# Second products with four places between TensorE and ScalarE, eleven for gathered rows, and bias products in fours

## The edit

Turned tiles (`psV`), their Gelu (`hT`) and the sums (`psY`) get four places each instead of two; the added banks are those of `psH` and `psT`. TensorE turns three halves ahead of the one that it multiplies. Gathered rows of first halves have eleven seats instead of seven; four of them are the room `stage`, whose first load of mixed weights now waits until 47 halves are turned. Six of these gathers are issued once the sums of the first half are stored and the last mixed tile of the second pass is done, ahead of the wait for the stores of all products; four more follow it (before: four behind both waits). Gathers of threes in the second pass, and the stores of their sums, are spaced by 2.5 tiles instead of 3. The sixteen bias products go in fours after tiles 36, 40, 44 and 48 of the second pass. Small tables move to rooms that are free. Scatters stay at a lag of seven turns.

```diff
-DEEP = 7
+DEEP = 11
+LAG = 7
+PLACES = 4
+BIAS_AT, BIAS_STEP = 36, 4
...
-                            seats = (i % (DEEP if kind == "first" else QUAD + 1),)
+                            seats = ((i + QUAD + 1) % DEEP if kind == "first" else i % (QUAD + 1),)
...
-                    hT = xh.rearrange("p (s k n) -> p s k n", s=2, k=KQ)
+                    hT_more = sb(main, "f_hT_more", [P, HH])
+                    hT = [a.rearrange("p (k n) -> p k n", k=KQ) for a in (
+                        xh[:, 0:HH], xh[:, HH:2 * HH], hT_more[:, :], lists_room[:, :])]
...
+                    turned = [psV[:, 0, :], psV[:, 1, :], psH[:, 0, :], psH[:, 1, :]]
+                    y_banks = [psY[:, 0, 0:D], psY[:, 1, 0:D], psT[:, 0, 0:D], psT[:, 1, 0:D]]
...
-                                    pool.wait_ge(h_mm, LT + SPACE * u)
+                                    pool.wait_ge(h_mm, LT + 5 * u // 2)
                                 for k in range(TOP):
                                     three(u, k)
 
+                            all_sums(0)
+                            pool.wait_ge(h_mm, mixed_at[-1] + 1)
+                            for n in range(DEEP - QUAD - 1):
+                                hidden(n)
                             all_products(1)
-                            all_sums(0)
-                            for n in range(QUAD):
+                            for n in range(DEEP - QUAD - 1, DEEP - 1):
                                 hidden(n)
-                            done, spread_over = QUAD, FIRST - QUAD - LATE
+                            done, spread_over = DEEP - 1, FIRST - DEEP + 1 - LATE
...
-                                if n >= FIRST + DEEP - 1:
-                                    scatter(n - DEEP + 1)
+                                if n >= FIRST + LAG - 1:
+                                    scatter(n - LAG + 1)
...
-                                wait(pe, hT_ready, m - 1)
+                                if m < PLACES:
+                                    pe.wait_ge(po_ready, 2 * LT)
+                                else:
+                                    pe.wait_ge(hT_ready, m - PLACES + 1)
...
-                                    pe.wait_ge(ya_ready, min(n - 1, FIRST))
-                                    wait(pe, yo_ready, n - 1 - FIRST)
+                                    pe.wait_ge(ya_ready, min(n - PLACES + 1, FIRST))
+                                    wait(pe, yo_ready, n - PLACES + 1 - FIRST)
...
-                            for i in range(TT):
-                                bias(i)
-                            turn_hidden(0)
+                                j = i - BIAS_AT
+                                if 0 <= j < TT and j % BIAS_STEP == 0:
+                                    for b in range(j, j + BIAS_STEP):
+                                        bias(b)
+                            for m in range(PLACES - 1):
+                                turn_hidden(m)
                             for m in range(TILES):
-                                if m + 1 < TILES:
-                                    turn_hidden(m + 1)
+                                if m + PLACES - 1 < TILES:
+                                    turn_hidden(m + PLACES - 1)
                                 contract(m)
...
-                            hidden_T(0)
+                            for m in range(PLACES - 1):
+                                hidden_T(m)
                             for m in range(TILES):
-                                if m + 1 < TILES:
-                                    hidden_T(m + 1)
+                                if m + PLACES - 1 < TILES:
+                                    hidden_T(m + PLACES - 1)
...
-                                if i >= SPACE * summed + 8 and summed < TT:
+                                if i >= 5 * summed // 2 + 8 and summed < TT:
...
+                                    else:
+                                        sp.wait_ge(hT_mm, FIRST)
```

More of the change, by code:

```diff
@@ L1533, in top3_mixture, with room @@
             with st:
-                wt = sb(st, "f_wt", [P, R, TOP, TT])
-                rows = sb(st, "f_rows", [P, TOP, TT], U32)
-                toks = sb(st, "f_toks", [P, 2, LT], U32)
+                past_keys = ctxT[:, :, :].rearrange("p k n -> p (k n)")
+                W_T, W_R = R * TOP * TT, TOP * TT
+                wt = past_keys[:, 0:W_T].rearrange("p (r k t) -> p r k t", r=R, k=TOP)
+                rows = past_keys[:, W_T:W_T + W_R].rearrange("p (k t) -> p k t", k=TOP).bitcast(U32)
+                toks = past_keys[:, W_T + W_R:W_T + W_R + 2 * LT].rearrange("p (r i) -> p r i", r=2).bitcast(U32)
+                lists_room = sb(st, "f_lists_room", [P, HH])
+                taken = [0]
+                def room(n):
+                    taken[0] += n
+                    assert taken[0] <= HH
+                    return lists_room[:, taken[0] - n:taken[0]]
                 half_toks = sb(st, "f_half_toks", [P, 2, LT], U32)
@@ L1551, in top3_mixture @@
                 tmp = carve(TOP * TT * E1).rearrange("p (k t e) -> p k t e", k=TOP, t=TT)
-                iota = sb(st, "f_iota", [P, P])
-                below_b = sb(st, "f_below_b", [P, P], BF16)
-                ones_b = sb(st, "f_ones_b", [P, P], BF16)
+                iota = room(P)
+                below_b = room(P // 2).bitcast(BF16)
+                ones_b = room(P // 2).bitcast(BF16)
                 under = carve((E1 + 1) * E1).rearrange("p (a e) -> p a e", e=E1)
                 spread = carve(2 * (E1 + 1) * E1).rearrange("p (h a e) -> p h a e", h=2, e=E1)
-                tokid = sb(st, "f_tokid", [P, TT])
-                spare = sb(st, "f_spare", [P, LT])
+                tokid = room(TT)
+                spare = room(LT)
                 dest = sb(st, "f_dest", [P, LT], U32)
-                pair = sb(st, "f_pair", [P, LT])
-                pairi = sb(st, "f_pairi", [P, 2, LT], I32)
-                first = sb(st, "f_first", [P, TT])
+                pair = room(LT)
+                pairi = room(LT).bitcast(I32).unsqueeze(1)
+                first = carve(TT)
                 OWN = PLAIN * E1 + 2 * HALVES * E1
@@ L1577, in top3_mixture @@
                 half_at = sb(st, "f_half_at", [P, HALVES])
-                over_all = sb(st, "f_over_all", [P, HALVES])
-                own = sb(st, "f_own", [P, PLAIN + HALVES])
+                over_all = half_at
+                own = room(PLAIN + HALVES)
                 pk = sb(st, "f_pk", [P, TOP, TT])
@@ L1582, in top3_mixture @@
                 part = sb(st, "f_part", [P, 2, TOP, TT], I32)
-                pdiv = sb(st, "f_pdiv", [P, TOP, TT])
-                pmod = sb(st, "f_pmod", [P, TOP, TT])
+                pdiv = pk
+                pmod = carve(TOP * TT).rearrange("p (k t) -> p k t", k=TOP)
                 at_row = carve(AR * TOP * P // 2).bitcast(F16).rearrange("p (a k n) -> p a k n", a=AR, k=TOP)
@@ L1793, in top3_mixture @@
                     xTk = sb(main, "f_xTk", [P, LT, KD, P])
+                    stage = sb(main, "f_stage", [P, 2, KD * HH])
                     y_part = xTk[:, :, :, :].rearrange("p i k n -> p i (k n)")
@@ L1801, in top3_mixture @@
                     hg = [shared[:, i * HH:(i + 1) * HH] for i in range(QUAD + 1)] + \
-                         [sel[:, i * HH:(i + 1) * HH] for i in range(DEEP - QUAD - 1)]
+                         [sel[:, i * HH:(i + 1) * HH] for i in range(2)] + \
+                         [stage[:, i // 2, i % 2 * HH:(i % 2 + 1) * HH] for i in range(DEEP - QUAD - 3)]
                     hs = spent[:, 0:2 * HH].rearrange("p (s h) -> p s h", s=2)
-                    hT = xh.rearrange("p (s k n) -> p s k n", s=2, k=KQ)
+                    hT_more = sb(main, "f_hT_more", [P, HH])
+                    hT = [a.rearrange("p (k n) -> p k n", k=KQ) for a in (
+                        xh[:, 0:HH], xh[:, HH:2 * HH], hT_more[:, :], lists_room[:, :])]
                     last = W[:, 0:TT * TOP * D].rearrange("p (i k d) -> p i k d", k=TOP, d=D)
@@ L1807, in top3_mixture @@
                     g = [a[:, 0:GR * TOP * HH].rearrange("p (s k h) -> p s k h", s=GR, k=TOP) for a in late]
-                    den = sb(main, "f_den", [P, R, TT])
+                    den = carve(R * TT).rearrange("p (r t) -> p r t", r=R)
                     b2 = att[1][7]
-                    stage = sb(main, "f_stage", [P, 2, KD * HH])
                     dwT = shared[:, QUAD * HH:QUAD * HH + TT * EP].rearrange("p (q n) -> p q n", n=P)
@@ L1815, in top3_mixture @@
                     psY = ps(main, "f1_psY", [P, 2, BANK])
+                    turned = [psV[:, 0, :], psV[:, 1, :], psH[:, 0, :], psH[:, 1, :]]
+                    y_banks = [psY[:, 0, 0:D], psY[:, 1, 0:D], psT[:, 0, 0:D], psT[:, 1, 0:D]]
                     psN, psF, psD, psP, psZ = psV[:, 0, :], psV[:, 1, :], psY[:, 0, :], psY[:, 1, :], psH
-                    bias_banks = [psT[:, 0, 0:D], psT[:, 1, 0:D], psY[:, 0, 0:D], psY[:, 1, 0:D]]
```

(58 more changed lines are left out.)

## The computation

```python
x_addr = x_flat @ P_w.T
dw1 = _route_dense(x_addr @ U1.T, K, TAU)      # [2048, 12], three weights a row
dw2 = _route_dense(x_addr @ U2.T, K, TAU)
dw3 = _route_dense(x_addr @ U3.T, K, TAU)
h = _apply_mixture(x_flat, dw1, W1)            # sum_e dw1[n,e] * (W1[e] @ x[n])
h = jax.nn.gelu(h, approximate=False)
y = _apply_mixture(h, dw2, W2)                 # sum_e dw2[n,e] * (W2[e] @ h[n])
y = y + dw3 @ b2
return x + y
```

## Where the time went without the edit

| | |
|---|---|
| median of 3 | 1184.03 us (1183.37 to 1191.17) |
| the profiled execution | 1184.64 us, its span 1182.4 us |
| busy, share of the span | PE 89%, PEld 66%, DVE 48%, ACT 34%, POOL 31% |
| mean granted TensorE clock | 0.958 |
| chain that ended last, largest lines | PE L2172 14%, PE L2118 12%, PE L2150 3% |

### Profiler output for the unedited kernel

How to read it: one execution, slowest core, us unless ns; L and a number is a source line. 1 busy time by engine, 2 the same in 40 slices (tenths; PEclk the granted TensorE clock), 3 DMA queues, 4 the chain that set the end, 5 groups by cost and what they waited for, 6 DMA issues and landing times.

```text
span 1182.4 us, 19016 instructions
## 1 busy us (share of the span) xinstructions
PE 1055.9 (89%) x5987; PEld 779.3 (66%) x5987; DVE 564.1 (48%) x1159; ACT 405.5 (34%) x803; POOL 362.7 (31%) x401
## 2 busy tenths in 40 slices
PE   7999999998999999999669999799577789889895
PEld 4888745788998886888534443333466678767663
DVE  4988767774444545776797331443222220111114
ACT  1666644332112224655134443233122233223320
POOL 1220100000121001011034442553566654666650
PEclk8999999998999999999869999999788989999998
DMA  7000050002992008500225567999887877456547
GB/s 214 1 1 0 1 176 1 1 1 65 348 344 67 1 0 293 196 0 1 79 68 197 193 201 253 312 302 377 260 269 245 275 238 237 133 191 205 168 146 289
DMA packets 92417, 187.61 MB, mean 159 GB/s; under 512 B 13821, under 2 KB 34287, under 8 KB 92348
## 3 DMA queue, kind: packets, MB, share of 16 engines
q1 hardware_dynamic: 64482, 109.97, 26.9%
q0 software_dynamic: 22416, 69.75, 19.1%
q10 hardware_dynamic: 5450, 6.95, 1.7%
HBM read 136.57 MB, written 52.17 MB: 160 GB/s over the span
## 4 chain that ended last, share of the span: by engine, by line
PE 36%; issue 5%; DMA 4%; DVE 3%; another core or an unknown queue 2%; ACT 1%; ACTq 0%; SPq 0%; POOL 0%; DVEq 0%; POOLq 0%
PE f_psY L2172 14%; PE f_psH L2118 12%; PE f_psV L2150 3%; PE f_psH L2121 2%; PE f_psY L2175 2%; DMA W<-p_d 1%; DMA p_d<-shared 1%; PE f_psT L2101 1%; DMA W<-in_f_W2T 1%; ACT a_W L2233 1%; DVE W L1694 1%; DVE f_xTk L2372 0%; PE f_psV L90 0%; DMA h_d<-a_W 0%
## 5 line engine op out<-in xcount | busy, mean ns | idle before, releaser
L2172 PE MATMUL f_psY<-W,a_W 128*128 x768 | 195.3, 400 | 42.3 <-ACT a_W L2233 17.2
L2172 PEld LDWEIGHTS f_psY<-W,a_W 128*128 128x128 f32 x768 | 145.3, 200 | 65.9 <-issue 48.4
L2118 PE MATMUL f_psH<-W,f_xTk 128*128 x384 | 176.6, 597 | 6.5 <-issue 3.2
L2118 PEld LDWEIGHTS f_psH<-W,f_xTk 128*128 128x128 f32 x384 | 67.9, 190 | 80.7 <-issue 80.4
L1736 POOL DMA_INDIRECT W<-p_d,f_rows x96 | 96.4, 1004 | 70.1 <-issue 25.3
L2233 ACT ACTIVATE a_W<-f_psV 128x512 f32<-128x512 f32 x108 | 64.1, 598 | 141.0 <-PE f_psV L2150 69.0
L2228 ACT ACTIVATE shared<-f_psH 128x512 f32<-128x512 f32 x108 | 64.4, 597 | 138.2 <-PE f_psH L2118 83.2
L1736 POOL DMA_INDIRECT shared<-h_d,f_half_toks x82 | 79.3, 967 | 72.0 <-PE f_psV L2150 21.2
L2348 DVE TENSOR_SCALAR a_W<-W,f_wt 128x512 f32<-128x512 f32 x32 | 16.0, 499 | 172.2 <-DMA W<-p_d,f_rows 102.2
L2372 DVE TENSOR_TENSOR f_xTk<-f_psY,f_xTk 128x256 f32<-128x256 f32 x47 | 19.4, 423 | 129.6 <-PE f_psY L2172 102.4
L1736 POOL DMA_INDIRECT a_W<-xn_d,f_toks x54 | 52.9, 979 | 86.3 <-PE f_psT L2101 48.9
(11 more groups left out here) (324 smaller groups left out, 1975.4 us busy)
## 6 DMA issues: line engine op xcount, KB each, us to landing
p_d<-shared SPq DMA_DIRECT2D x108, 256.0 KB
W<-in_f_W1T SPq DMA_DIRECT2D x24, 512.0 KB, 10.2
W<-in_f_W2T SPq DMA_DIRECT2D x24, 512.0 KB
m_wg<-in_m_Wg SPq DMA_DIRECT2D x16, 512.0 KB, 4.2
m_wu<-in_m_Wu SPq DMA_DIRECT2D x16, 512.0 KB, 5.9
m_wd<-in_m_Wd SPq DMA_DIRECT2D x16, 512.0 KB, 6.2
h_d<-a_W SPq DMA_DIRECT2D x32, 256.0 KB
f_stage<-in_f_W2T SPq DMA_DIRECT2D x12, 512.0 KB
```

What stands on the lines that cost most here:

```text
L2118: mm = pe.matmul(psH[:, n % 2, :], xTk[:, i, k, :], W1[c][:, e, k, :], start=k == 0, stop=k == KD - 1)
L2172: mm = pe.matmul(psY[:, n % 2, 0:D], hT[:, m % 2, k, :], W2[c][:, e, k, :], start=begin_sum, stop=end_sum)
```

## Forecast, written ahead of the run

The prediction took TensorE's waits for stalled ScalarE and GpSimd's gathers to bound the second products. It summed 25 us (first halves) + 10 us (second halves) = 35 us gained, less 2 for contention: 1151 us, range 1134 to 1172.

## On the chip

The edit hardly moved the run time (+0.28%).

The kernel after takes 1188.88 us (median; 1181.61 to 1196.04), the kernel before 1184.9 us in the same runs. The ratio is 1.0028, interval 1.0015 to 1.0042. I had said 1151 us. The profiled execution of the kernel after took 1186.4 us, its span is 1184.2 us.

What follows compares the result with a forecast made beforehand.

Steps and rivals of the forecast that it cites:

- Four places would give back the 17.2 us that TensorE waited for the Gelu, and 8 us around them: Second products: four places let ScalarE be some 6.5 us late, covering its stalls of about 5 us; 17.2 us plus 8.
- The 10.2 us wait for W2 stays: Second products: TensorE's wait of 10.2 us for the W2 loads was expected to remain after the change.
- GpSimd's last gather of first products' rows moves from 965.0 to 956: Mixed gathers from about 841: 48 + 33 gathers take 101 us, stalls some 14 us, so the last goes out at 956.
- TensorE, with ten tiles in hand, gets there at the same time, so second halves start at 968 to 970: End of first halves: TensorE arrives about when the last sums are stored, by about 966; 25 us gained.
- Of the 159 us from the first scatter to the last, 149 stay: Second halves: a gather and a scatter cost GpSimd about 2.57 us a turn, near TensorE's pace; 10 us gained.
- Moving the bias products saves 3 us more where the first products end and the second begin, mostly hidden: Join of first and second products: moving the bias products saves 3 us, mostly hidden by the W2 wait.
- The strongest other way: W2 loads and closer sums crowd full DMA queues: first products 10 us slower, TensorE waits 15 more; 1190 us, no separate chance.

## Afterwards

### Why the prediction was wrong

The main cause: from 836 to 962 us TensorE is held back by the gathers that GpSimd sends one behind the other, 1.25 us apart, and the change leaves every one of them in place (43 of hidden tiles and 48 of first products' rows in either kernel, the last at 965.0 us before and 959.8 us after; six of them go out before 830 us after). Shown by leaving 32 of them out: that took 38 us off the kernel before (1184.9 to 1146.5 us) and 39 us off the kernel after (1188.9 to 1149.5 us), and TensorE's idle time in those 126 us fell from 36 and 39 us to 10 and 12. The gathers hold TensorE back in two ways. Close together they come with hold-ups of TensorE and ScalarE; spaced to 1.45 us the hold-ups were gone from the trace, but then the rows came late and the kernel took 1183.8 us. By which path gathers hold up the other two engines is not shown, nor how the 40 us divide between the two ways. The change by its parts moved nothing: with the four places alone the ratio to the kernel before was 0.9992, with all the rest and two places 1.0003, and both intervals hold 1.

- **Four places would give back the 17.2 us that TensorE waited for the Gelu, and 8 us around them.** Wrong, and this is the step that failed. The waits went to 0.5 us, as said, but came back as waits on nothing, 38.5 us of them between 836 and 962 us (4.1 us before); TensorE's idle time there was 36.4 us before and 39.0 after. ScalarE was not slow at its own work: both engines were held at the same time, and room between two engines that stand still together covers nothing. There was a hint in the chain that ended last: 5.34 us at 919.6 put down to another core or an unknown queue, and not to ScalarE. I read it as a stall of ScalarE alone.
- **The 10.2 us wait for W2 stays.** Wrong: it vanished. It was the same kind of standstill. ScalarE had been held until 859.2 and TensorE went on at 860.3; with only a quarter of each load of W2 the kernel before still stood still for 11.2 us at one go, now put down to ScalarE.
- **GpSimd's last gather of first products' rows moves from 965.0 to 956.** Right in kind: the first gather of a hidden tile moved 10.9 us (10 said), and the last of the others went out at 959.8, 5.3 us earlier in place of 9. The 81 gathers of the loop that mixes both kinds took 115.7 us, where 101 + 14 = 115 us had been added up; the loop began at 844.1 and not at 841.
- **TensorE, with ten tiles in hand, gets there at the same time, so second halves start at 968 to 970.** Wrong by 27 to 29 us: the last first half was copied at 996.8 (991.9 before). When GpSimd's last gather of first products' rows went out, 43 hidden tiles had been gathered and only 30 first halves copied, 17 short of 47; before it was 34. So rows lay ready and TensorE did not take them: it had been held from 853 to 880 us, where one product took 17 us instead of 1.9. Gathers 0.2 us further apart removed this from the trace and took the time from 1188.9 to 1183.8 us. They brought the other limit up: TensorE then waited 22 us for rows, as 81 gathers carry only 33 tiles, one tile in some 3 us at 1.25 us each, against TensorE's pace of 2.17.
- **Of the 159 us from the first scatter to the last, 149 stay.** Wrong: 158.4 (158.9 before). That both engines were near their own pace there, which the forecast itself noted, fits this; no run takes this part alone.
- **Moving the bias products saves 3 us more where the first products end and the second begin, mostly hidden.** TensorE turned its first hidden tile 3.2 us earlier, and was back at 4 first halves fewer when the last gather of first products' rows went out. No run takes this part alone.
- **The strongest other way was crowded DMA queues, 1190 us.** The number is near, the mechanism is not: cutting the traffic by a sixth (a quarter of each load of W2) or by a quarter (gathers of a quarter of the width) left the idle time at 36 and 38 us.

Why the change is 4 us slower and not equal is open. One thought is that with four places TensorE turns tile m+3, and waits for its rows, before it multiplies tile m. The runs don't bear it out: with the four places alone the ratio was 0.9992 (0.997 to 1.0013), below the interval of the whole change (1.0015 to 1.0042), and TensorE's waits in the kernel after hardly ever ended on rows. With 32 gathers left out the kernel after is again the slower one (1149.5 and 1146.5 us), but those intervals overlap. What the traces do show is that the kernel after loses more in the hold-up: TensorE is busy 10.6 us between 850 and 882 us, and was 19.7 us before.

### What to carry to other kernels

If one engine is late for another, look whether both stand still at the same times before giving them more room: compare the busy time and the granted clock of a fixed stretch, since a label on a wait can change while the idle time stays. Count the gathers of GpSimd in a stretch and multiply by their fixed cost: 32 gathers fewer gave 38 and 39 us here, and gathers of a quarter of the width gave nothing. Ways to need fewer, such as two or three rows in one or gathers moved to a stretch where GpSimd has time, were not tried. An engine that runs ahead by more places needs its input earlier; here that showed no cost and no gain.

### What was unexpected of the hardware

- While GpSimd issues indirect gathers at 1.25 us without a pause, TensorE's and ScalarE's steps can both be slowed at once: single matmuls mostly 2 to 3.5 us apart and ScalarE one piece in 10.5 us, for 26 us (853 to 880 us in the kernel after), while the later two of VectorE's three steps of a sum keep their 0.75 us and follow without a gap. The crawl outlasted the last gather (874.4 us) by some 5 us. At 1.45 and at 1.85 us apart there was none of this in the two traces taken, each of the fastest execution of its kernel. The profile says that it is so and not by which path. Whether the profiler's own records share that path can't be told from here; the profiled execution (1186.4 us) lies among the others (median 1188.9 us).
- It does not follow the DMA engines' load: TensorE idles 38.2 us at a share of 0.64 (199 GB/s), and 11.5 and 9.8 us at 0.77 and 0.82 (253 and 265 GB/s) with fewer gathers.
- An indirect gather of 128 rows costs GpSimd mostly 0.94 to 0.95 us and 0.30 us to the next, for rows of 2,048 B and of 512 B alike. The Trainium skill, "DMA: Bandwidth & Descriptors", section "SWDGE vs HWDGE vs iDMA", says that for DMAs issued from GpSimd software on GpSimd computes the descriptors and appends them to rings in SBUF. A cost that goes with the number of gathers of 128 rows and not with their bytes agrees with that; that the rings are what TensorE stumbles over is not shown by any run here.
